# Gathers requested further ahead, two weight loads held back, and the first FFN's weighed sum moved to VectorE

## What was changed

Three things are changed. The second FFN has six buffers of gathered rows instead of four, so that GpSimd asks for the rows of tile j+6, not j+4, before it sends tile j; and the weights of tiles 2 and 3 are requested only when the rows of tiles 0 and 1 have landed. In the fourth FFN the rows of expert e+3, not e+2, are requested before the results of expert e are sent; there are still two buffers, so the request waits until the rows of expert e+1 have been transposed. In the first FFN ScalarE's scaling and GpSimd's add become one operation of VectorE for each block of 128 tokens (`add_half`), which reads the down product from PSUM, weighs it and adds it to `x_mid`, right after the next part's product for the hidden rows.

```diff
--- before.py
+++ after.py
@@ -141,6 +141,7 @@
 ROWS = ["bv1", "bv2", "bo2", "b2"]
 CONSTS = ["ident", "causal", "causal_t", "decay_t", "cos", "sin", "misc", "before", "count"]
 COLUMNS3 = E3 * len(SLOT_TILES)
+ROW_TILES = 6
 
 
 def wait(eng, sem, count):
@@ -277,7 +278,6 @@
         w_dn = w_all[:, :, 2 * HALF:].rearrange("p e (k d) -> p e k d", d=D)
         silu = probs[:, 0:2, :]
         w0 = w_all[:, :, :].rearrange("p e n -> p (e n)").rearrange("p (e c n) -> p e c n", c=3, n=P)
-        scaled = decayed[:, :, :].rearrange("p (q c) d -> p q (c d)", q=2)
         hid = sb("hid", [P, NH, 4, HALF])
         mask_i = hid[:, 1, 0:2, :].rearrange("p a (c k) -> p (a c) k", k=P).bitcast(I32)
         v1_f = hid[0:32, 0, 0, :]
@@ -297,7 +297,7 @@
         row_of = sb("row_of", [P, 2 * NB], I32)
         row_f = sb("row_f", [P, NB])
         x_slot = sb("x_slot", [P, 2, len(SLOT_TILES), D])
-        tile_x = [x_slot[:, n % 2, n // 2, :] for n in range(4)]
+        tile_x = [x_slot[:, n % 2, n // 2, :] for n in range(ROW_TILES)]
 
         x_slot_t = kv[:, :, :].rearrange("p b d -> p (b d)")[:, 0:2 * CAP].rearrange("p (e c) -> p e c", e=2)
         y_slot = x_in[:, 0:2 * len(SLOT_TILES), :].rearrange("p (e t) d -> p e t d", e=2)
@@ -352,7 +352,7 @@
         act_route = sem("act_route")
         gu_ready, silu_ready, hid_ready, y_ready, acc_done = (
             sem("gu_ready"), sem("silu_ready"), sem("hid_ready"), sem("y_ready"), sem("acc_done"))
-        ffn_done, w0_loaded, y_scaled, wts_ready = sem("ffn_done"), sem("w0_loaded"), sem("y_scaled"), sem("wts_ready")
+        ffn_done, w0_loaded = sem("ffn_done"), sem("w0_loaded")
         low_hi, low_q_ps, low_q_ready = sem("low_hi"), sem("low_q_ps"), sem("low_q_ready")
         low_ps, low_ready, f2_ps, f2_act, f2_y, f2_added = (
             sem("low_ps"), sem("low_ready"), sem("f2_ps"), sem("f2_act"), sem("f2_y"), sem("f2_added"))
@@ -367,7 +367,8 @@
         y_slot_ready = sem("y_slot_ready")
         sums_sent = [sem("sums_sent0"), sem("sums_sent1")]
         counts_ps, experts_ready = sem("counts_ps"), sem("experts_ready")
-        tile_loaded, w_loaded, sums1_sent = ([sem(f"{name}{n}") for n in range(4)] for name in ("tile_loaded", "w_loaded", "sums1_sent"))
+        w_loaded, sums1_sent = ([sem(f"{name}{n}") for n in range(4)] for name in ("w_loaded", "sums1_sent"))
+        tile_loaded = [sem(f"tile_loaded{n}") for n in range(ROW_TILES)]
         tile_ps, tile_t, up_ps, gelu_ready, tile_y = sem("tile_ps"), sem("tile_t"), sem("up_ps"), sem("gelu_ready"), sem("tile_y")
         tile_done = sem("tile_done")
         sums1_loaded = [sem(f"sums1_loaded{c}") for c in range(NB // 2)]
@@ -457,6 +458,8 @@
             sp.wait_ge(experts_ready, 1)
             for j in range(TILES1):
                 wait(sp, tile_y, j - 3)
+                if j in (2, 3):
+                    sp.wait_ge(tile_loaded[j - 2], 16)
                 e = sp.value_load(expert_of[0:1, j:j + 1], min_val=0, max_val=E1 - 1)
                 sp.dma_start(w_tile[j % 4], a["w12"][bass.ds(e, 1), :, :].rearrange("o k n -> (o k) n")).then_inc(w_loaded[j % 4], 16)
             for n in range(4):
@@ -607,27 +610,18 @@
             attention(FIRST)
 
 
-            for q in range(PARTS0):
-                if q == 0:
-                    plain_roots(1)
-                if q == 9:
-                    input_roots(SECOND[0])
-                if q == 12:
-                    input_roots(SECOND[1])
-                pool.wait_ge(y_scaled, q + 1)
-                wait(pool, acc_done, q)
-                if q in (0, E0):
-                    pool.wait_ge(resid_done, F0.r0 + 4 * (q // E0 + 1))
-                cut = x_mid[:, 4 * (q // E0):4 * (q // E0) + 4, :]
-                pool.tensor_tensor(cut, cut, scaled[:, q % 2, :].rearrange("p (c d) -> p c d", d=D), ALU.add).then_inc(acc_done, 1)
+            plain_roots(1)
+            input_roots(SECOND[0])
+            input_roots(SECOND[1])
             attention(SECOND, -1)
             inverse_root(F1.m0, NB)
 
 
             def gather(j):
 
-                wait(pool, tile_ps, j - 3)
-                pool.indirect_dma_start(tile_x[j % 4], None, table1, bass.IndirectOffsetOnAxis(ap=gather_of[:, j:j + 1], axis=0)).then_inc(tile_loaded[j % 4], 16)
+                n = j % ROW_TILES
+                wait(pool, tile_ps, j - ROW_TILES + 1)
+                pool.indirect_dma_start(tile_x[n], None, table1, bass.IndirectOffsetOnAxis(ap=gather_of[:, j:j + 1], axis=0)).then_inc(tile_loaded[n], 16)
 
             def send(j):
 
@@ -637,12 +631,12 @@
             pool.wait_ge(cleared, 48)
             pool.wait_ge(stored1, 16 * NH)
             pool.wait_ge(gather_ready, 1)
-            for j in range(4):
+            for j in range(ROW_TILES):
                 gather(j)
             pool.wait_ge(send_ready, 1)
             for j in range(TILES1):
-                if j + 4 < TILES1:
-                    gather(j + 4)
+                if j + ROW_TILES < TILES1:
+                    gather(j + ROW_TILES)
                 send(j)
             attention(THIRD)
             inverse_root(F2.m0, NB)
@@ -669,12 +663,12 @@
 
             pool.wait_ge(stored3, 16 * 2 * NH)
             pool.wait_ge(gather_ready, 2)
-            slots(0)
-            slots(1)
+            for e in range(3):
+                slots(e)
             pool.wait_ge(send_ready, 2)
             for e in range(E3):
-                if e + 2 < E3:
-                    slots(e + 2)
+                if e + 3 < E3:
+                    slots(e + 3)
                 results(e)
 
 
@@ -991,7 +985,7 @@
                     if q == 1:
                         pe.wait_ge(resid_done, F0.r0 + NB)
                     pe.wait_ge(hid_ready, q + 1)
-                    wait(pe, y_scaled, q - 1)
+                    wait(pe, acc_done, q - 1)
                     for c in range(4):
                         m = pe.matmul((PV, POST)[p][:, c * P:(c + 1) * P], hid[:, p, 0, c * P:(c + 1) * P], w0[:, e, 2, :], start=True, stop=True)
                     m.then_inc(y_ready, 1)
@@ -1020,7 +1014,7 @@
                         stack_queries(first, 1)
                 down(PARTS0 - 1)
                 pe.wait_ge(hid_ready, PARTS0)
-                pe.wait_ge(y_scaled, PARTS0)
+                pe.wait_ge(acc_done, PARTS0)
 
             def low_rank():
                 for th in range(NH):
@@ -1072,8 +1066,8 @@
                 n_k = F1.tiles
 
                 def rows_of(j):
-                    n = j % 4
-                    pe.wait_ge(tile_loaded[n], 16 * (j // 4 + 1))
+                    n = j % ROW_TILES
+                    pe.wait_ge(tile_loaded[n], 16 * (j // ROW_TILES + 1))
                     wait(pe, tile_t, j)
                     pe.transpose(bank[6][:, 0:P], tile_x[n], ident).then_inc(tile_ps, 1)
 
@@ -1369,8 +1363,6 @@
                     act.wait_ge(gu_ready, q + 1)
                     wait(act, hid_ready, q - 1)
                     act.activation(silu[:, q % 2, :], bank[q % 2][:, :], ACT.Silu).then_inc(silu_ready, 1)
-                    if q > 0:
-                        scale_half(q - 1)
                     if q == 2:
                         half_t(1)
                     if q == 4:
@@ -1385,17 +1377,6 @@
                         queries(first, 0)
                     if q == 15:
                         queries(first, 1)
-                scale_half(PARTS0 - 1)
-
-            def scale_half(q):
-
-                th, e, p = q // E0, q % E0, q % 2
-                act.wait_ge(wts_ready, th + 1)
-                act.wait_ge(y_ready, q + 1)
-                wait(act, acc_done, q - 1)
-                for c in range(4):
-                    m = act.activation(scaled[:, p, c * P:(c + 1) * P], (PV, POST)[p][:, c * P:(c + 1) * P], ACT.Copy, scale=wts[:, 4 * th + c, e:e + 1])
-                m.then_inc(y_scaled, 1)
 
             context_t(0)
             act.wait_ge(set_pe, PE_SET["maps"])
@@ -1776,7 +1757,6 @@
                     dst = wts[:, 4 * th:4 * th + 4, :]
                     link(dve.memset(dst[:, :, 0:1], 1.0))
                     shared_out(7, 0.0, dst[:, :, 1:8], nb)
-                    dve.sem_inc(wts_ready, 1)
 
             def route_f1():
                 dve.wait_ge(logits_ps, 3)
@@ -1917,11 +1897,22 @@
                     cut = x[:, 4 * th:4 * th + 4, :]
                     dve.scalar_tensor_tensor(cut, x_mid[:, 4 * th:4 * th + 4, :], tgs[:, 4:5], cut, ALU.mult, ALU.add).then_inc(ffn_done, 1)
 
+                def add_half(q):
+                    th, e, p = q // E0, q % E0, q % 2
+                    dve.wait_ge(y_ready, q + 1)
+                    wait(dve, acc_done, q)
+                    for c in range(4):
+                        b = 4 * th + c
+                        m = dve.scalar_tensor_tensor(x_mid[:, b, :], (PV, POST)[p][:, c * P:(c + 1) * P], wts[:, b, e:e + 1], x_mid[:, b, :], ALU.mult, ALU.add)
+                    m.then_inc(acc_done, 1)
+
                 first, second = SECOND[0:2]
```

(3 more changed lines are left out.)

## The program it belongs to

```python
# layer 0: a shared expert and 7 routed ones, all computed for every token
shared = silu(xt @ Wg_s) * (xt @ Wu_s) @ Wd_s
g = jnp.einsum('th,ehi->tei', xt, Wg_r)
u = jnp.einsum('th,ehi->tei', xt, Wu_r)
hmid = silu(g) * u
combined = jnp.einsum('tei,eih,te->th', hmid, Wd_r, wts)
...
# layer 1: each token goes to the best of 8 experts (128 -> 512 -> 128)
top_vals, top_idx = jax.lax.top_k(logits, TOP_K)
weights = jax.nn.softmax(top_vals, axis=-1)
h = jax.nn.gelu(jnp.einsum('td,edh->teh', flat, W1), approximate=False)
y = jnp.einsum('teh,ehd->ted', h, W2)
out = (w_top1[:, None] * y_sel).reshape(B, S, D)
...
# layer 3: 8 experts, each takes the 320 tokens with the largest gates
top_g, tok_idx = jax.lax.top_k(gates.T, cap)
xe = x[tok_idx]
h = jax.nn.silu(jnp.einsum('ech,ehi->eci', xe, gate_w)) * jnp.einsum('ech,ehi->eci', xe, up_w)
ye = jnp.einsum('eci,eih->ech', h, down_w) * top_g[..., None]
out = jnp.zeros_like(x).at[tok_idx.reshape(-1)].add(ye.reshape(-1, H))
```

## The kernel as it stood

| | |
|---|---|
| time, median of 3 runs | 716.13 us (716.08 to 716.76) |
| profiled execution, its own time | 721.79 us |
| its span | 720.0 us |
| busy PE, DVE, ACT, POOL | 537.7, 347.1, 270.7, 185.7 us |
| share of PE, DVE, DMA, POOL, ACT in the chain that ended last | 57%, 13%, 8%, 7%, 5% |
| mean granted TensorE clock | 0.866 of full speed |

### One profiled run, no edit

One profiled execution on the slowest core, in us unless ns is written; L12 is line 12 of the kernel. 1 busy time (PEld: TensorE's weight loads), 2 busy tenths in 40 slices (PEclk: granted clock), 3 DMA queues, 4 the chain that ended last, 5 costly groups with the idle time before them and its releaser, 6 DMA issues.

```text
span 720.0 us, 12068 instructions
## 1 busy us (share of the span) xinstructions
PE 537.7 (75%) x4193; PEld 369.0 (51%) x4193; DVE 347.1 (48%) x974; ACT 270.7 (38%) x572; POOL 185.7 (26%) x220
## 2 busy tenths in 40 slices
PE   3898999888998799799835773899955212389880
PEld 2565666655755456566434663566522211267650
DVE  4555676656553555466551013555534566332222
ACT  2254655544446466456502221355524100122211
POOL 3104153344120244300003651000000100435631
PEclk9998999999999999799955995799967555599996
DMA  7252312122122000133114754222100100033413
GB/s 224 59 129 48 72 42 67 42 53 55 45 61 74 1 0 21 43 74 78 24 32 138 242 158 131 68 63 60 41 1 0 58 1 0 27 104 110 122 38 97
DMA packets 69612, 48.70 MB, mean 68 GB/s; under 512 B 8370, under 2 KB 63412, under 8 KB 69556
## 3 DMA queue, kind: packets, MB, share of 16 engines
q1 hardware_dynamic: 65300, 42.18, 21.8%
q0 software_dynamic: 2496, 4.59, 2.7%
q10 hardware_dynamic: 1760, 1.19, 0.6%
HBM read 23.63 MB, written 5.44 MB: 40 GB/s over the span
## 4 chain that ended last, share of the span: by engine, by line
PE 57%; DVE 13%; DMA 8%; issue 7%; POOL 7%; ACT 5%; SPq 1%; DVEq 0%; ACTq 0%; POOLq 0%
PE bank L817 6%; PE bank L834 6%; PE bank L836 5%; DMA x_slot<-table,gather_of 5%; PE bank L846 5%; PE bank L802 4%; PE bank L1147 4%; PE bank L770 3%; PE bank L771 3%; PE bank L858 3%; PE bank L986 2%; POOL token_sums L667 2%; PE bank L1157 2%; ACT q_st L1280 2%; PE bank L996 1%
## 5 line engine op out<-in xcount | busy, mean ns | idle before, releaser
L1294 ACT ACTIVATE probs<-bank 128x512 f32<-128x512 f32 x160 | 95.6, 598 | 109.8 <-PE bank L836 108.7
L1569 DVE TENSOR_REDUCE neg_max<-bank 128x4 f32<-128x512 f32 x160 | 107.6, 687 | 28.1 <-PE bank L817 26.5
L817 PE MATMUL bank<-k_blk,q_st 128*128 128x512 f32 x160 | 87.8, 554 | 8.0 <-DVE neg_max L1569 2.6
L834 PE MATMUL bank<-q_blk,k_st 128*128 128x512 f32 x160 | 82.6, 516 | 0.7 <-DVE max_t L1575 0.6
L836 PE MATMUL bank<-max_t,selm 128*128 128x128 bf16 x640 | 66.1, 228 | 0.0
L846 PE MATMUL bank<-probs,v_pad 128*32 128x128 f32 x1280 | 59.4, 282 | 4.3 <-ACT probs L1294 4.2
L836 PEld LDWEIGHTS bank<-max_t,selm 128*128 128x128 bf16 x640 | 37.8, 101 | 39.6 <-issue 38.8
L770 PE MATMUL bank<-qk_hi,sel 128*128 128x256 f32 x144 | 45.9, 339 | 11.8 <-DVE qk_lo L1555 5.8
L1147 PE MATMUL bank<-kv,w_all 128*128 128x320 f32 x128 | 43.7, 493 | 0.8 <-ACT kv L1449 0.6
L555 POOL COPY v_pad<-v_st 128x128 f32<-128x128 f32 x32 | 11.5, 361 | 126.0 <-PE bank L846 118.3
L846 PEld LDWEIGHTS bank<-probs,v_pad 128*32 128x32 f32 x1280 | 27.6, 108 | 28.9 <-ACT probs L1294 14.6
(11 more groups left out here) (319 smaller groups left out, 1031.9 us busy)
## 6 DMA issues: line engine op xcount, KB each, us to landing
q_blk<-q_st SPq DMA_DIRECT2D x160, 64.0 KB, 2.0
k_blk<-k_st SPq DMA_DIRECT2D x128, 64.0 KB, 2.0
w_all<-in_w SPq DMA_DIRECT2D x8, 512.0 KB, 4.6
hid<-in_w SPq DMA_DIRECT2D x7, 512.0 KB, 5.3
w_all<-in_g SPq DMA_DIRECT2D x8, 256.0 KB, 2.8
w_all<-in_u SPq DMA_DIRECT2D x8, 256.0 KB, 3.1
w_all<-in_d SPq DMA_DIRECT2D x8, 256.0 KB, 2.9
table<-x_row SPq DMA_DIRECT2D x6, 256.0 KB, 2.6
```

The source lines that it names most:

```text
L817: pe.matmul(dst[:, :], q_st[:, q.e, g, :], k_blk[:, q.e, g, :], start=not mask, stop=True, skip_group_check=True).then_inc(s_ready, 1)
L834: pe.matmul(dst[:, :], k_st[:, q.u.k % 2, q.e, g, :], q_blk[:, q.e, g, :], start=not mask, stop=False, skip_group_check=True)
L1294: act.activation(probs[:, g, :], SHIFT[g % 2][:, :], ACT.Exp, scale=q.u.layer.scale).then_inc(exp_done, 1)
L1569: dve.tensor_reduce(neg_max[:, q.e, QUAD * g:QUAD * (g + 1)], SCORE[g % 2][:, :].rearrange("p (h k) -> p h k", h=QUAD), AX_X, ALU.max, neg ...
```

## A guess before measuring

It took TensorE's waits for gathered rows to limit the last and tiled FFNs, and in the first FFN VectorE in the routing, TensorE in the second half. 716.1 - 9 - 4 - 1 = 702 us, range 696 to 710.

## On the chip

Run time went down by 3.2%.

The changed kernel takes 693.25 us (691.77 to 695.18, four runs) against 716.44 us (716.08 to 717.15): a ratio of 0.9677 with an interval of 0.9651 to 0.9703, or 21 to 25 us off. The forecast was 14 us off.

What follows compares the result with a forecast made beforehand.

Steps and rivals of the forecast that it cites:

- Rows one expert further ahead in the fourth FFN: Last FFN: three TensorE stops for gathered rows go, each costing 2.5 to 3.85 us; 9 us off.
- Rows two tiles further ahead, weights held back: Tiled FFN: most later row waits go, weights take back part, first rows come sooner; together 4 us off.
- 6.8 us of waits for rows go: Tiled FFN: with two more tiles ahead, the 6.8 us of row waits after the first tile mostly go.
- waits for weights take back two thirds of them: Tiled FFN: weights, 512 KB a tile into four buffers, are next to be late; two thirds of 6.8 us given back.
- the first rows come 2 us sooner: Tiled FFN: first rows take 4.69 us beside four weight loads; holding back two frees about 2 us.
- The first FFN: the step that failed: First FFN: VectorE's 64 weighed adds set against removing GpSimd's 20.3 us of adds; net 1 us off.
- 4 us lost where VectorE leads, in the routing: First FFN's routing: VectorE leads there, so its new adds are not hidden and add some 4 us.
- 2 us back from the norm: First FFN's norm: one took 776 ns beside GpSimd's adds; without them an estimated 2 us comes back.
- 3 us at the end: End of the first FFN: with GpSimd's adds gone, an estimated 3 us comes back.
- 22 were estimated: First FFN: VectorE's 64 adds at 0.35 us each, 22 us, hiding in the second half where TensorE sets the pace.

## Review

### Why the time fell by more than was forecast

**What set the outcome.** The kernel went from 716.4 to 693.3 us, 23 us less. Between the same marks of the two traces the fourth FFN gave 10.4 us, the tiled FFN 4.2 us, and the first FFN with the attention behind it 8.5 us; some 1.4 us came back in later stages. The forecast was 9, 4 and 1, in sum 14 us.

**Rows one expert further ahead in the fourth FFN: right.** The forecast took TensorE's stops of about 2.5 us for gathered rows, three of them, at 2.5 to 3.9 us each; the stage gave 3.5 us for each. In the changed kernel the transposes stand 8.12 us apart with no stop. With the gather changes alone this stage took 75.8 us against 86.1 before; with the first FFN's change alone it took 86.3 us.

**Rows two tiles further ahead, weights held back: the mechanism right, the size in part by luck.** The forecast was that 6.8 us of waits for rows go, that waits for weights take back two thirds of them, and that the first rows come 2 us sooner. In the trace the 6.8 us went, but those for weights grew from 1.0 to 7.0 us: 0.8 us was left, not 2.3. Another 1.4 us, in no term of the sum, came from TensorE's busy time, 34.6 us instead of 35.9 for the same number of matmuls, and made up for it. The first gather took 2.73 instead of 4.69 us. Without the held-back weights it took 5.18 us, and the tiles 1.7 us more.

**The first FFN: the step that failed.** The forecast set VectorE's new work against GpSimd's adds and came to 1 us net: 4 us lost where VectorE leads, in the routing, 2 us back from the norm and 3 us at the end. Measured, 8.5 us came off.

- The 4 us lost were 0.1 us: from the down product of the sixth part to that of the ninth, the stretch of the routing, TensorE took 8.68 us before and 8.77 after. The adds cost 17.9 us of VectorE (22 were estimated), mostly in time in which it had been idle. In the routing each part's adds cost 1.12 us, and three instructions that had lasted 0.93, 1.05 and 1.20 us beside GpSimd's adds fell to under 0.2 us: 2.6 us back against 3.4 us spent. The norm alone had been read that way in the forecast, not the routing.
- The norm gave the 2 us, and 1.7 us more that the sum had left out: before, TensorE waited 3.21 us for it, and its next four products took 3.23 us and the down products behind them 1.43 us, at a granted clock of 0.56 over the four; after the change it waited 1.21 us, and they took 1.88 us (at 1.00) and 1.05 us.
- ScalarE's freed queue gave 1.3 us near the middle: the silu behind two table loads no longer stands behind scalings as well.
- At the end the maxima of the next attention's scores came 1.4 us earlier, less than the 3 us forecast, but the attention then gained 2.4 us more: the granted clock, 0.50 in the stretch from 5 to 13 us behind its first score, was 0.79. That clock is not explained by the earlier maxima alone: the same new first FFN had 1.00 there in another execution, and with GpSimd fills put in it had 0.56 behind equal waits.

**The cause, shown by putting it back.** Sixteen GpSimd adds of 128x512 that nothing waits for were put beside the unchanged new VectorE program. This stage, from the first gate product to the first gather of the tiles, then took 145.6 us, against 137.3 in the changed kernel and 145.8 before. About 1 us of the 8.35 us stood ahead of the first of these adds, at a granted clock of 0.53 where the changed kernel has 1.00; the other 7.3 us followed them, 6.3 of it at the norm, in the routing, at the next attention's norm and ahead of its first maxima. The kernel's time rose by about 6 us. So GpSimd's adds beside VectorE were what made the stage slow, and their removal is the main cause of the gain that was not forecast. With ScalarE's scalings put back instead the stage took 140.8 us, 3.5 us more, though the kernel's time did not show it. The 7.3 and the 3.5 us together are more than the 8.5 us gained, as they would be if they overlap or if VectorE's own adds cost something, so a share for each can't be given.

**Why the adds cost.** Beside an add that read SBUF, a routing instruction with both inputs in SBUF lasted 1.26 us, as long as the add; beside a fill, which reads nothing, it lasted 0.19 us. The Trainium skill, "SBUF — State Buffer", section "Who interferes with whom", states that a VectorE instruction with two SBUF inputs contends with a GpSimd instruction that reads SBUF, not with one that only writes. This trace agrees. The product of a PSUM and an SBUF operand took 0.68 us with one of the put-back adds (1.27 us) running over most of it, and a mean of 0.69 us without adds. The Trainium skill says in that section that a VectorE instruction with at most one SBUF input, outside the two-port modes, does not contend, and this trace agrees. A `tensor_scalar` of 128x4 took 0.97 us beside a fill of 0.95 us, and 0.17 us elsewhere. By the same section of the Trainium skill `tensor_scalar` can enter a two-port mode, in which it can contend with GpSimd; the mode itself is not shown by these runs, only the length. The order of GpSimd's queue does not explain the rest: with the adds or the fills put in, each root that VectorE waits for started within 0.1 us of its input. With fills in place of the adds the stage took 4.1 us more than in the changed kernel: 2.0 us at `tensor_scalar` instructions of that kind, the two norms among them, and 2.1 us in the attention behind, at a lower granted clock whose cause is not shown.

### What to carry to other kernels

Before an elementwise sum is put on GpSimd as free work, look at VectorE's small instructions in the same stretch: here one that lasted 0.9 to 1.3 us where its like lasts 0.2 had met a GpSimd instruction, and the price of the sum was that, plus what TensorE lost in clock behind the stop. A product that lies in PSUM was weighed and added by VectorE at 0.28 us a block, as fast beside GpSimd's adds as without them. When gathers are asked for further ahead, name the next limit (here the weights) and count only what is left above it; where a queue is in order, what counts is how many sends stand ahead of the gather.

### What the runs showed of the hardware that was not expected

- A VectorE instruction of 128x4 elements, 0.17 us by itself, lasted 0.97 us beside a GpSimd fill, and 1.20 us beside a GpSimd add.
- Behind a stop of TensorE of 3.21 us the next four 128x512 products took 3.23 us, at a granted clock of 0.56; behind one of 1.21 us they took 1.88 us, at 1.00.
- The granted clock also differed where program and stops were the same: the first FFN's first eight products took 5.30 us in one trace, with 0.53 over their first 3.6 us, and 3.60 us at 1.00 in the others.
